# First attention's recurrence: key-query products per head in half-height tiles, the state faded on POOL, values unpadded

**Profile.** The page is one execution under the profiler, slowest core; times in us unless marked ns, Lnnn a source line. Parts: engine busy times, 40 slices in busy tenths (PEclk is TensorE's granted clock), DMA queues, the critical chain, the costliest instruction groups (busy, mean ns, idle before and its releaser), DMA issues.

```text
span 7686.0 us, 116641 instructions
## 1 busy us (share of the span) xinstructions
PE 6975.0 (91%) x32960; PEld 3408.3 (44%) x32960; DVE 5291.2 (69%) x11353; ACT 3683.1 (48%) x4935; POOL 1174.7 (15%) x1680
## 2 busy tenths in 40 slices
PE   7798998989999899998999989999899998999988
PEld 5245263452634426354363543535435363452633
DVE  5757678576685757857578575775757767576674
ACT  3353635546354463544545445354454544536345
POOL 1012021120201202012020120201202011020211
PEclk9899999999999999999999999999999999999999
DMA  1101001010100101001010010100101001010010
GB/s 41 31 7 33 6 23 22 7 33 11 27 11 7 33 11 28 11 7 33 11 28 11 7 37 7 28 11 7 37 7 28 11 7 37 7 30 8 7 37 7
DMA packets 109212, 144.49 MB, mean 19 GB/s; under 512 B 25216, under 2 KB 61056, under 8 KB 108544
## 3 DMA queue, kind: packets, MB, share of 16 engines
q1 hardware_dynamic: 108544, 136.32, 8.6%
HBM read 86.43 MB, written 48.23 MB: 18 GB/s over the span
## 4 chain that ended last, share of the span: by engine, by line
PE 46%; issue 26%; DVE 14%; POOL 7%; ACT 5%; DMA 1%; DVEq 1%; SPq 0%; POOLq 0%; ACTq 0%
PE banks L1087 12%; PE bank L1269 11%; DVE neg L1003 8%; PE bank L1241 8%; PE bank L1087 6%; PE banks L1256 5%; POOL r L654 3%; ACT r L773 3%; PE banks L1094 2%; POOL ln_s L638 1%; PE bank L1301 1%; DVE ln_x L866 1%; POOL xs L643 1%; POOL xf L648 1%; POOL ln_s L636 1%
## 5 line engine op out<-in xcount | busy, mean ns | idle before, releaser
L1003 DVE TENSOR_REDUCE neg<-bank 128x1 f32<-128x512 f32 x4096 | 2608.3, 685 | 602.0 <-PE bank L1241 591.2
L773 ACT ACTIVATE r<-banks 128x1024 f32<-128x1024 f32 x2048 | 2017.9, 1026 | 1169.7 <-PE banks L1256 1164.8
L1241 PE MATMUL bank<-k_stack,q_stack 96*128 96x512 bf16 x3072 | 1119.8, 393 | 288.3 <-DVE neg L1003 106.9
L1269 PE MATMUL bank<-r,v_aug 128*32 128x512 f32 x8192 | 1084.4, 604 | 15.4 <-ACT r L773 15.4
L1256 PE MATMUL banks<-q_stack,k_stack 99*128 99x512 bf16 x3072 | 909.4, 386 | 50.5 <-ACT r L773 38.2
L1241 PEld LDWEIGHTS bank<-k_stack,q_stack 96*128 96x128 bf16 x3072 | 271.6, 97 | 1368.2 <-DVE neg L1003 1148.6
L636 POOL TENSOR_TENSOR ln_s<-ln_s,cols 128x1 f32<-128x1 f32 x512 | 130.1, 254 | 4403.8 <-DVE ln_s L872 4403.8
L1087 PE MATMUL bank<-r 128*128 128x130 f32 (+1 forms) x3072 | 570.6, 312 | 13.2 <-DVE r L921 12.3
L1288 PE MATMUL banks<-r_a,w_f 128*128 128x512 f32 x1024 | 530.5, 623 | 29.9 <-DVE r L1050 29.5
L1301 PE MATMUL bank<-w_f,r 128*128 128x256 f32 x2048 | 520.4, 379 | 12.6 <-ACT r L688 12.6
L1087 PE MATMUL banks<-r_b,w_in 128*128 128x512 f32 x1024 | 490.6, 624 | 16.8 <-ACT r_b L700 11.9
(11 more groups left out here) (148 smaller groups left out, 8778.6 us busy)
## 6 DMA issues: line engine op xcount, KB each, us to landing
q_stack<-q_scratch SPq DMA_DIRECT2D x288, 128.0 KB, 6.9
q_scratch<-r SPq DMA_DIRECT2D x16, 1536.0 KB, 8.2
xs<-x SPq DMA_DIRECT2D x64, 256.0 KB, 2.8
out<-xf SPq DMA_DIRECT2D x32, 512.0 KB, 3.0
k_stack<-k_scratch SPq DMA_DIRECT2D x96, 128.0 KB, 5.6
r<-q_scratch SPq DMA_DIRECT2D x96, 128.0 KB, 11.4
k_scratch<-r SPq DMA_DIRECT2D x16, 384.0 KB, 4.2
q_stack<-m_parts SPq DMA_DIRECT2D x144, 8.0 KB, 1.9
```

What stands on the lines that cost most here:

```text
L773: a(probs[:, 4 * (c % 2) + h, :], ps03[:, lo:lo + 2, :].rearrange("p a n -> p (a n)"), ACT.Exp, scale=1.0 / HD ** 0.5).then_inc(S["p"], 1)
L1003: v.tensor_reduce(neg2[:, n, j:j + 1], src, AX.X, ALU.max, negate=True).then_inc(S["mx"], 1)
L1241: mm(bank[plan[key][0][0]], q_buf[g % 3][0:96, h, t * P:(t + 1) * P], k_stack[0:96, g, j * HALF:(j + 1) * HALF], start=True, stop=True).th ...
L1269: last = mm(bank[6 + j][32 * h:32 * h + 32, :], v_aug[:, c, g, :], probs[:, 4 * (c % 2) + h, j * HALF:(j + 1) * HALF], start=(c == 0), sto ...
```

**Old kernel.**

| | before |
|---|---|
| time, median of 3 runs | 7684.63 us (7682.11 to 7687.14) |
| span of the profiled execution | 7686.0 us |
| TensorE (PE) busy | 6975.0 us, 91% |
| VectorE (DVE) busy | 5291.2 us, 69% |
| ScalarE (ACT) busy | 3683.1 us, 48% |
| GpSimd (POOL) busy | 1174.7 us, 15% |
| DVE state update, 64x65, x768 | 215.0 us |
| DVE decay product, 128x256, x512 | 194.5 us |
| DVE query scaling, 64x512, x256 | 175.7 us |

**Computes.**

```python
q = _phi((x @ W_Q.T).reshape(b, t, H, DK))     # H = 8 heads, DK = 64, phi = elu + 1
k = _phi((x @ W_K.T).reshape(b, t, H, DK))
v = (x @ W_V.T).reshape(b, t, H, DK)
gamma = jax.nn.sigmoid(decay_log)
def step(carry, inp):
    S, z = carry
    qt, kt, vt = inp
    S = g4 * S + jnp.einsum('bhi,bhj->bhij', kt, vt)
    z = g3 * z + kt
    num = jnp.einsum('bhij,bhi->bhj', S, qt)
    den = jnp.sum(z * qt, axis=-1, keepdims=True) + EPS
    return ((S, z), num / den)
gate = jax.nn.sigmoid(x @ W_g_w.T + W_g_b).reshape(b, t, H, DK)
y = (outputs * gate).reshape(b, t, H * DK)
return y @ W_O.T
```

**Change tried.**

- `a`: instead of one product per pair with the block-diagonal queries (contraction over 128 rows, 256 columns), one per head, over the 64 rows that hold the head (128 columns). Head 0 of both pairs goes to bank 4, head 1 to bank 5. VectorE still multiplies by the decay in two operations of 128x256, now one per bank.
- `u`: both pairs of a step share one bank, and the values are read without the gap between heads. POOL multiplies the old state of both pairs by the chunk's decay into a new tile, `faded`; VectorE adds the product, in two operations of 64 rows by 2x65 where there were four of 64 rows by 65.
- `o`: the carried part is one product over 130 columns as before, but first; each head's own part is added behind it over its 65 columns, where before each was 130 columns wide with zeros.
- `project`: queries go to a plain tile `Qf` in one operation instead of two, their scaling is one operation instead of two, and values are copied in one instead of two.
- `init`: POOL no longer clears `Qbd` and the gaps of the values at the start of a sequence; it only sets the columns of ones.

```diff
-                        g.memset(r2[:], 0.0).then_inc(S["init"], 1)
...
+                        g.memset(Vz[:, :, :, DK::WIN].rearrange("p t a e -> p (t a) e"), 1.0).then_inc(S["init"], 1)
+                    elif k == "u":
+                        _, h, c, pp = key
+                        n = 2 * (h * TT + c) + pp
+                        if n >= 2:
+
+                            pool.wait_ge(S["state"], at(b, "state", n - 1))
+                            g.tensor_tensor(faded[:, pp, :, :], state[:, c % 2, 2 * pp:2 * pp + 2, :],
+                                            c_pow[:, 2 * pp:2 * pp + 2].unsqueeze(2).to_broadcast([P, 2, 2 * WIN]),
+                                            ALU.mult).then_inc(S["faded"], 1)
...
-                            v.scalar_tensor_tensor(Qbd[0:64, p, 0, :], src[0:64], 0.0, t_exp[0:64, i % 2, :],
-                                                   ALU.max, ALU.add)
-                            v.scalar_tensor_tensor(Qbd[64:128, p, 1, :], src[64:128], 0.0, t_exp[64:128, i % 2, :],
-                                                   ALU.max, ALU.add).then_inc(S["phi"], 1)
+                            v.scalar_tensor_tensor(Qf[:, p, :], src, 0.0, t_exp[:, i % 2, :], ALU.max, ALU.add).then_inc(S["phi"], 1)
...
+                        for e in range(2):
+                            (src,) = full(dve, b, key + (e,))
+                            v.tensor_tensor(Am[:, 2 * pp:2 * pp + 2, e * P:(e + 1) * P], src[:, 0:2 * P].rearrange("p (j n) -> p j n", j=2),
+                                            decay[:, 4 * pp + e:4 * pp + e + 3:2, :], ALU.mult).then_inc(S["am"], 1)
...
+                        n = 2 * (h * TT + c) + pp
+                        (src,) = full(dve, b, key)
+                        if n >= 2:
+                            dve.wait_ge(S["faded"], at(b, "faded", n - 1))
+                        for e in range(2):
+                            rows, cs = slice(64 * e, 64 * e + 64), slice(WIN * e, WIN * e + WIN)
+                            u = src[rows, 0:4 * WIN].rearrange("p (j n) -> p j n", j=2)[:, :, cs]
+                            new = state[rows, (c + 1) % 2, 2 * pp:2 * pp + 2, cs]
+                            if n < 2:
+                                last = v.tensor_copy(new, u)
+                            else:
+                                last = v.tensor_tensor(new, faded[rows, pp, :, cs], u, ALU.add)
+                        last.then_inc(S["state"], 1)
...
+                        for j in range(2):
+                            for e in range(2):
+                                rows, p = slice(64 * e, 64 * e + 64), 2 * pp + j
+                                last = product(bank[4 + e][:, j * P:(j + 1) * P], [(KT[rows, p, cs], Qf[rows, p, cs])])
+                                if j:
+                                    last.then_inc(fills(key + (e,)), 1)
...
-                            product(bank[plan[sub][0][0]][:, 0:2 * P].rearrange("p (e n) -> p e n", e=2),
-                                    [(KT[:, p, c * P:(c + 1) * P], Qbd[:, p, :, c * P:(c + 1) * P])]).then_inc(fills(sub), 1)
...
-                            terms = [(Am[:, p, e * P:(e + 1) * P], Vz[:, c, p, e * WIN:(e + 2) * WIN]) for e in range(2)]
...
+                                mm(o[:, j * 2 * WIN:(j + 1) * 2 * WIN], Qs[:, p, c * P:(c + 1) * P], state[:, c % 2, p, :], start=True, stop=True)
+                            for e in range(2):
+                                last = mm(o[:, (2 * j + e) * WIN:(2 * j + e + 1) * WIN], Am[:, p, e * P:(e + 1) * P], Vz[:, c, p, e * WIN:(e + 1) * WIN],
+                                          start=(e == 0 and not carried), stop=True, skip_group_check=True)
```

More of the change, by code:

```diff
@@ L232, in plan_banks @@
             if k == "a":
-                subs = [(key[:3] + (2 * key[3] + j,), [4 + j]) for j in range(2)]
+                subs = [(key + (e,), [4 + e]) for e in range(2)]
             elif k == "u":
-                subs = [(key[:3] + (2 * key[3] + j,), [(n + j) % 4]) for j in range(2)]
-                n += 2
+                subs = [(key, [n % 4])]
+                n += 1
             elif k == "o":
@@ L290, in program @@
         per = {
-            "x_in0": 32, "x_in1": 32, "init": 2, "xt": 4, "gz": 8, "gate": 8, "vz": 8,
-            "neg": 16, "er": 16, "phi": 16, "qs": 8, "kn": 8, "am": 32, "state": 28, "o_step": 32, "o_div": 16, "y": 16,
+            "x_in0": 32, "x_in1": 32, "init": 1, "xt": 4, "gz": 8, "gate": 8, "vz": 8,
+            "neg": 16, "er": 16, "phi": 16, "qs": 8, "kn": 8, "am": 32, "faded": 12, "state": 14, "o_step": 32, "o_div": 16, "y": 16,
             "yt": 8, "ln_step": 64, "ln_stat": 32, "ln_eps": 32, "ln_rstd": 32, "ln_done": 32,
@@ L371, in program @@
         r2 = sb("r2", [P, 4096])
-        Qbd = r2[:, :].rearrange("p (a e n) -> p a e n", a=NP0, e=2)
+        Qf = r2[:, 0:2048].rearrange("p (a n) -> p a n", a=NP0)
         attn = r2[:, 0:NT * D].rearrange("p (t n) -> p t n", t=NT)
@@ L375, in program @@
         r3 = sb("r3", [P, TT * NP0 * 3 * WIN])
-        Vz = r3[:, :].rearrange("p (t a n) -> p t a n", t=TT, a=NP0)
+        Vz = r3[:, 0:TT * NP0 * 2 * WIN].rearrange("p (t a n) -> p t a n", t=TT, a=NP0)
         q_parts = r3[:, 0:3072].bitcast(BF16).rearrange("p (i m n) -> p i m n", i=3, m=KD)
@@ L396, in program @@
         state = sb("state", [P, 2, NP0, 2 * WIN])
+        faded = sb("faded", [P, 2, 2, 2 * WIN])
         q_stack = sb("q_stack", [KSTACK, 2, GR, T], BF16)
@@ L434, in given_back @@
                 return "phi", 2 * (key[1] * NP0 + key[2]) + (k == "k") + 1
-            if k in ("a", "u"):
-                return {"a": "am", "u": "state"}[k], (key[1] * TT + key[2]) * NP0 + key[3] + 1
+            if k == "a":
+                return "am", (key[1] * TT + key[2]) * NP0 + 2 * key[3] + key[4] + 1
+            if k == "u":
+                return "state", 2 * (key[1] * TT + key[2]) + key[3] + 1
             if k == "o":
@@ L472, in fills @@
             return filled[plan[key][0][0]]
-        def two_heads(window):
-            return window.rearrange("p (w n) -> p w n", w=3)[:, 0:3:2, :]
         q_dram = nc.dram_tensor("q_scratch", [3, D, T], BF16).ap()
@@ L708, in turn @@
                         if t == 0 and h == 0:
[L709 to L713, removed]
+                            act.wait_ge(S["init"], at(b, "init", 1))
+                        a(Vz[:, t].rearrange("p a n -> p (a n)").rearrange("p (e n) -> p e n", n=WIN)[:, :, 0:DK],
+                          src.rearrange("p (e n) -> p e n", e=H0), ACT.Copy).then_inc(S["vz"], 1)
                     elif k in ("q", "k"):
@@ L892, in turn @@
                         else:
-                            if i == 0:
-                                dve.wait_ge(S["init"], at(b, "init", 1))
-                            v.scalar_tensor_tensor(Qbd[0:64, p, 0, :], src[0:64], 0.0, t_exp[0:64, i % 2, :],
-                                                   ALU.max, ALU.add)
-                            v.scalar_tensor_tensor(Qbd[64:128, p, 1, :], src[64:128], 0.0, t_exp[64:128, i % 2, :],
-                                                   ALU.max, ALU.add).then_inc(S["phi"], 1)
-                            dve.wait_ge(S["phi"], at(b, "phi", i + 1))
[L901 to L906, removed]
+                            v.scalar_tensor_tensor(Qf[:, p, :], src, 0.0, t_exp[:, i % 2, :], ALU.max, ALU.add).then_inc(S["phi"], 1)
+                            dve.wait_ge(S["phi"], at(b, "phi", i + 1))
+                            v.tensor_tensor(Qs[:, p, :].rearrange("p (c n) -> p c n", c=TT),
+                                            Qf[:, p, :].rearrange("p (c n) -> p c n", c=TT),
+                                            q_pow[:, p, :].unsqueeze(1).to_broadcast([P, TT, P]), ALU.mult).then_inc(S["qs"], 1)
                     elif k == "kn":
@@ L1150, in turn @@
                         _, h, c, pp = key
+                        cs = slice(c * P, (c + 1) * P)
+                        if c == 0:
+                            pe.wait_ge(S["phi"], at(b, "phi", 2 * (h * NP0 + 2 * pp + 1) + 2))
+                        for e in range(2):
+                            take(pe, b, key + (e,))
+                        for j in range(2):
[4 more added lines that the diff above has]
+                                    last.then_inc(fills(key + (e,)), 1)
+                    elif k == "u":
+                        _, h, c, pp = key
+                        if c == 0:
+                            pe.wait_ge(S["kn"], at(b, "kn", h * NP0 + 2 * pp + 2))
+                            pe.wait_ge(S["vz"], at(b, "vz", (h + 1) * TT))
+                        take(pe, b, key)
@@ L1170, in turn @@
+                            last = product(bank[plan[key][0][0]][:, j * 2 * WIN:(j + 1) * 2 * WIN], [(Kn[:, c, p, :], Vz[:, c, p, :])])
+                        last.then_inc(fills(key), 1)
                     elif k == "o":
@@ L1175, in turn @@
```

(15 more changed lines are left out.)

**Effect.** The edit hardly moved the run time (+0.27%).

The changed kernel takes 7713.11 us, median of 20 runs (7682.36 to 7720.18), against 7687.10 us for the kernel before in 20 runs (7681.83 to 7694.17): a ratio of 1.0027, 95% interval 1.0021 to 1.0034. It is slower by 26 us, where 7640 was forecast. The runs of the changed kernel fall in two groups, five between 7682 and 7690 us and fifteen between 7706 and 7720; the profiled one took 7706.5. What sets them apart is not known: only this one execution was traced.

A forecast was written before the change was run, and what follows sets the result against it. TensorE was taken to bound the recurrence (33.58 us busy of 34.00). Halves would give 6.9 us per sequence, of which the POOL chain leaves 2.5 to 3, some 45 us in 16: 7640 us, range 7585 to 7705.

The forecast's parts named there:

- half-height products: Key-query products in the recurrence: if the upper and lower row halves run side by side, a step saves about 0.43 us.
- about nothing for the second recurrence: Second recurrence, whose last steps are VectorE's: keeps about nothing of the saving; the first keeps about 3 us of 3.5.
- 65-column passes: Output products in the recurrence: each still needs a full weight load, every 0.11 us or so, so no gain counted.
- chain through POOL: Recurrence: division, gate product, fading, state additions take about 3.3 us per step, 4.4 with layer norm; 7.7 per pair.
- way to the other side: Recurrence: halves' loads go one after another, POOL chain adds about 0.2 us per pair; 7710 us; slower by over 0.2%: 0.25.
- clearing that POOL no longer does: Dropped clearing lies in stretches where TensorE has no gaps; no saving counted.
- VectorE's shorter query work: Halved query operations lie in stretches where TensorE has no gaps; no saving counted.

**Why the prediction was wrong.**

The forecast was 7640 us, faster by 45; the measured time is 7713 us, slower by 26 (ratio 1.0027, interval 1.0021 to 1.0034).

**The main cause was not in the forecast at all: the rotation of the PSUM banks.** The forecast looked only at what the edited lines do, and took the stretches around them as they were, so this term stood in it at nothing. With one bank per step in place of two for the state products, 14 uses of the rotation fall away in each sequence, and the first two transposes of the next sequence get the banks of the last two outputs of the sequence before, which VectorE reads last. TensorE's wait for that layer norm grew from 11.3 to 42.0 us, while its wait for the next input's load fell from 34.3 to 10.0; together that is 6.4 us more. Most of the loss is the slower work around it: the stretch from the first pass of the output projection to the ninth projection pass of the next sequence is 19.8 us on average, 17.7 before, 31 us over the 15 places. The granted clock of the span fell from 0.979 to 0.972 (to 0.976 in the kernel before with the banks shifted at that place). The number that shows the cause: in the kernel before, with nothing changed but the banks at the end of a sequence, the time is 7721.7 us against 7686.5 (ratio 1.0045, interval 1.0028 to 1.0062); in the changed kernel, giving those back takes 36 us off, to 7677.3. With every bank as before, the change takes 7659.0 us, ratio 0.9965 (0.9953 to 0.9977). So the work of the change is a gain of 27 us, and its side effect made it a loss.

**The half-height products were mis-sized.** The forecast gave them 0.43 us per step, half of the 0.86. The group takes 0.65, a saving of 0.21, and part of that is paid at the seams: the full-height products behind it need 0.10 more, and the change from the output projection to the next half-height group costs 0.15 (of which 0.07 is there too when the same eight passes run over all 128 rows, 1.79 for 1.72). Per chunk of two steps 0.10 us is left of the 0.86 that was forecast.

TensorE also waits 42.7 us for VectorE's decay products, which empty the banks of the key-query products, 12.3 before. That is 1.9 us more per sequence, and the forecast left it out. It is the same with POOL's fading put ahead of its gate product (42.8), so it doesn't come from POOL. By the code, the banks of both halves must now have been read before a group starts, where each pair had a bank of its own. Per sequence the recurrences with the projection between them are 1.4 us shorter in the trace, where 2.5 to 3 were expected: 1.7 by the second one's first output projection, less 0.3 behind that. The forecast of about nothing for the second recurrence was near, but not by its mechanism, since the 0.3 are lost in the same way when POOL's fading comes first.

That the halves do overlap was right: over all 128 rows the same eight passes take 0.95, and the kernel then takes 7686.1 us, 27 more, the whole gain. The Trainium skill, in "TensorEngine Tiling (Array Packing)", section "Theoretical Speedup", gives a dimension of up to 64 a tiling factor of two and up to twice the speed. Here it was 0.95 / 0.65, 1.46 times.

**The 65-column passes were right.** The forecast counted no gain for them, because each still needs a full weight load. Eight passes of 65 columns take 0.83 us in the first steps (1003.86 to 1004.69), 0.10 each, nearly what 130 columns take (0.11), with a full weight load of 128 columns ahead of each. The Trainium skill, in "TensorE: Matmul & The Clock Gate", section "LDWEIGHTS (loading the stationary operand)", has the load's time go by its columns, 128 / 1.2 = 107 ns as an estimate from it; the traces agree in the distance from one load to the next, 0.10 to 0.11 us, while the record of a single load lasts 0.19. That the loads hold these passes to 0.10 us is argued from this and was not tested.

**The chain through POOL was there, and bound nothing.** The forecast let POOL's gate product and fading, and VectorE's state addition behind them, set the pace. The length of this chain was forecast at 7.7 us per chunk, and VectorE's divisions for the same kind of step are 7.78 us apart (1012.57 to 1020.35). That is partly luck: the two steps take 2.96 and 4.82 us where 3.3 and 4.4 were forecast, and fading takes 0.62 us where 0.78 was. And it was a mistake to let the chain hold TensorE back. TensorE doesn't need a step's state until the next chunk. VectorE falls 0.4 us behind TensorE in this chunk and 0.1 in the next (7.48 us, 1020.35 to 1027.83, against 7.41, 1022.38 to 1029.79), and there the recurrence ends. With the fading ahead of the gate product VectorE's 137 us of waits went, and a chunk on TensorE took 7.38 us, 7.37 before that edit.

**The way to the other side was named with the wrong mechanism.** The forecast had a slower kernel at 7710 us if the weight loads of the halves went one after the other. The time came out near that by chance, as the loads do overlap: eight of them in 0.52 us, where eight full ones take 0.97. The clearing that POOL no longer does and VectorE's shorter query work were forecast to save nothing. No run takes them out alone, but the kernel that keeps them and runs the key-query products over all rows takes the time of the kernel before.

The sum of what was measured: 7686 before, 27 less by the work, 36 more by the banks at the end of a sequence, is 7695; 18 more are missing to 7713. TensorE's wait for the query parts, 101.5 us against 88.9 with every bank restored, is 13 us longer. The first two are shown. The last isn't explained: the write of these parts takes 9.1 or 8.2 us to land from one kernel to the next, also with all banks restored, and TensorE's wait behind it is 101 to 103 us against 88 to 96. The kernel with the fading ahead of the gate product and every bank restored met the longer one and took 7679.7 us. Each kernel was traced once, so whether it is the kernel or the execution that sets the longer write stays open. What the times do show is that the banks together cost the changed kernel 54 us (7713 with its own, 7659 with every bank as before), 36 of them where one sequence follows another.

**What to carry to other kernels.**

Where users share buffers in rotation, a change in the number of uses moves all that come later, also in code that wasn't touched: work out, before and after, which user each buffer had last, above all across the loop's edge, and keep the count's remainder if it was good. When a kernel gets slower at a place that the diff doesn't touch, look at which wait changed its releaser there. A tiled product is to be costed with its seams: short tiled groups between full-height ones keep a part of the gain only.

**What the hardware showed that was not expected.**

- A half-height group of eight passes of 128 columns takes 0.65 us, and full-height work behind it is 0.10 us late (0.55 for 0.45), full-height ahead of it about 0.15 (1.88 for 1.72; 1.79 with eight full-height passes of 128 columns behind it). Loads of the two halves do overlap: the same eight loads end within 0.52 us.
- A wait of 0.4 us between two groups of transposes cost 35 us over the 15 places where one sequence follows another, 2.3 each. In the trace of the changed kernel 1.3 us of it stands ahead of the projections, and 0.8 in their first eight passes, which take 5.95 us for 5.17 with no wait between them. The clock goes down with it: over 20 us around such a place it was granted at 0.74 to 0.83, where it had been 0.83 to 0.91.
- POOL's fading of 260 columns with a broadcast factor takes 619 ns on average, less than its product of 256 columns at 773 ns.
- The write of the query parts to DRAM lands after a median of 8.1 to 8.2 us in five of the eight traces and 9.1 in three, although it is the same transfer in all.
